# The output bias of the attention part: added in phase one to the group in place, or in phase two to the group loaded again

## The chip, the cores and the metric

The kernel runs on one core of one Trainium2 chip. The metric is the device time of one execution in microseconds (us); the median of several runs counts.

## The reference

The input x has 128 batches of 64 rows and 1024 columns, float32. Each batch has an id of 0 to 15 which chooses its weights. Cut to what matters:

```python
def cond(x, weights, ids):            # weights[ids]: 64 x 64 for each batch
    return einsum('bct,bcd->bdt', x, weights[ids])
def attn(x, Wqkv, bqkv, Wo, bo):      # d = 256, one head
    q, k, v = (x @ Wqkv + bqkv) split in three
    return softmax(q @ k.T / 16) @ v @ Wo + bo
def cond2(x, ids, weight):            # weight[ids]: 1024 x 1024 for each batch
    return einsum('bsi,boi->bso', x, weight[ids])
def ffn(y, W, b, A, B, gate_w, gate_b):
    # y @ W.T + b, and a product of low rank (8, 16, 32 or 64), the rank
    # chosen for each row by the largest of four gate scores
x = x + attn(cond(x), ...)            # phase one; bo is the output bias
x = x + ffn(cond2(x), ...)            # phase two
```

The change is about `bo`, which has one value for each of the 1024 columns.

## The kernel before

Every float32 operand of a product is split into a float16 "hi" part and a float16 "lo" part (the rest), and three products (hi hi, hi lo, lo hi) stand for one. ScalarE (ACT) makes the hi parts, VectorE (DVE) the lo parts, TensorE (PE) multiplies. SyncE (SP) and GpSimd (POOL) issue the transfers. There is no scheduler: each engine has its own program, written out in order, and waits on semaphores.

Batches go in pairs and two pairs make a group, so there are 32 groups. `xr` is a ring of four groups in SBUF, with x stored as columns on partitions: a chunk m of 128 columns of a group is a tile of 128 x 256. `i` counts two groups, `u` is the group in it, `q` the pair in it (0 to 3), and `j = q % 2` the pair in its group.

**Phase one** (to about 810 us) loads a group of x, does the attention pair by pair (`a_step`), and while the next group is at work finishes the one before: ScalarE adds `bo` to the eight chunks (`out_chunks`, L768 to L780; in `a_step` it is called through `oo`), PE multiplies the eight chunks of the output projection (`out_products`), and VectorE adds each product (`residual`, L1062 to L1071). The semaphore `s_ft` says that a chunk has its bias, `s_res` that it has its product. SP then stores the group to `x1` in memory. ScalarE and VectorE also split the 64 units of the weights `w2` for phase two (`unit_hi` L749, `unit_lo` L992), which SP loads through `stage`.

**Phase two** has the batches in another order, sorted by id, so that the big weights are loaded once each. SP loads a group of `x1` into the ring, two groups ahead. A step of it (`b_step`, one pair) is, on PE: four sets of `cond2` (`cond_set`, t = 0 to 3, L1513 and L1515), with the gate of the pair before (L1528, L1530) behind the first; then at j = 1 two products of the ffn for this group (`ffn_early`), at j = 0 the other five and the low rank products for the group before (`ffn`, L1587 to L1604). The ffn is a Strassen scheme of seven products, which needs sums T1 to T4 of the quarters of y.

For each set, `y_set` copies and adds on both engines in turn: ScalarE L875, VectorE L1218, ScalarE L877 (y hi), VectorE L1221 (y lo). The split of the next pair (`x_hi` L724 on ScalarE, `x_lo` L1037 on VectorE) stands between two sets. At j = 1 follow `t_add` (L1231 to L1241), `t_hi` (L882) and `t_lo` (L1246); then ScalarE adds the ffn bias to the group's eight chunks (`out_chunks` with `phase_b`, L780) and copies the first product (`first_product`, L902), which `first_sum` (L1110) adds. At j = 0 VectorE works on the gate (`gating`, up to L1302, which makes the two halves of the tile `mhl`), ScalarE copies its transpose (`middle_copy`, L896), and VectorE adds the products (`sums`, L1085 and L1091).

What PE waits for in `ffn`, in its order:

```python
wait(pe, s_u1, i, 2, u + 1)                        # first_product
product(i, u, S2, T2, yps).then_inc(s_f, 1)
transposes(i, u)                                   # waits for gating
product(i, u, S1, T1, xps, stop=False)
lora(i, u, 1, *bl[1], xps).then_inc(s_f, 1)        # waits for middle_copy
summed(i, u, 2)                                    # first L1085 of sums
product(i, u, S3, T3, yps).then_inc(s_f, 1)
```

Of the kernel before, what the change touches and what calls it, by code (L numbers as in the profile page):

```python
# [28 lines left out]
K = T // P  # L29
# [38 lines left out]
def wait(eng, sem, i, a, b):  # L68

    if isinstance(i, int):  # L70
        if a * i + b > 0:
            eng.wait_ge(sem, a * i + b)
    else:
        assert a + b > 0, "the first looped step would wait for nothing: peel it"
        eng.wait_ge(sem, a * i + b)


def build(nc, NB, x_in, ids_in, wc_in, wqkv_in, wo_in, w2_in, w_in, ag_in, bl_in, bias_in, gb_in, out, x1, ws, wk, wm):
    NP = NB // 2
# [10 lines left out]
    with ctx:  # L90
# [3 lines left out]
        def sem(name):  # L94
            return ctx.enter_context(nc.semaphore(name))
# [174 lines left out]
        s_bd, s_bdh = sem("lora_difference"), sem("lora_difference_hi")  # L270
        s_tf, s_th, s_tl = sem("t_summed"), sem("t_hi"), sem("t_lo")
        s_u1, s_sum = sem("first_product_copied"), sem("out_quarter_summed")
        s_f, s_ft, s_res = sem("out_chunk_done"), sem("residual_biased"), sem("out_chunk_residual")

        s_turn_sp, s_turn_dve, s_turn_pool = sem("sp_turns"), sem("dve_turns"), sem("pool_turns")
# [441 lines left out]
        def _(act):  # L717
            Copy, Iden = ACT.Copy, ACT.Identity

            def x_hi(i, q, phase_b=False):  # L720

                x_ready(act, i, q, phase_b)
                for b in range(2):
                    last = nc.scalar.activation(split_view(q, b, 0), batch_view(i, q, b), Copy, scale=SX)  # L724
                last.then_inc(s_xh, 1)
# [39 lines left out]
                act.wait_ge(s_bd, 1)  # L765
                nc.scalar.activation(bd_h[:, :], bdf, Copy, scale=SW).then_inc(s_bdh, 1)

            def out_chunks(i, u, ms, phase_b=False):  # L768


                n0 = FA if phase_b else 0
                b0 = B_F if phase_b else B_O
                for m in ms:
                    x_ready(act, i, 2 * u + 1, phase_b)
                    split = (NP if phase_b else 0) + 2 * u + 2
                    wait(act, s_xl, i, 4, split)
                    if phase_b and m == 0:
                        act.sem_inc(s_turn_act, 1)
                    ring = chunk_view(2 * i + u, m)
                    nc.scalar.activation(ring, ring, Iden, bias=bias[:, b0 + m:b0 + m + 1]).then_inc(s_ft, 1)  # L780

            def z_hi(i, q):

# [8 lines left out]
            def a_step(i, q, last=False):  # L792
                u, j = q // 2, q % 2
                before = group_before(i, u)

                def oo(n):
                    if before:
                        out_chunks(*before, out_share(q, n, last))
                    elif n % 2 == 1:
                        chunk_hi(K + 2 * q + n // 2)  # L800

                end = last and q == 3
                if end:
                    oo(0)
                else:
                    unit_hi(i, q, (0,))
                    oo(0)
                wait(act, s_qk, i, 4, q + 1)
                for c in range(4):
                    e = nc.scalar.activation(qkh[:, c, :], qk_block(q % 2, c), Iden, bias=biasq[:, c:c + 1])  # L810
                    if c % 2 == 1:
                        e.then_inc(s_qkh, 1)
                unit_hi(i, q, (0,) if end else (1, 2))
                if end:
                    oo(1)
                wait(act, s_sm, i, 4, q + 1)
                nc.scalar.activation(ex[:, :], sm[:, :], ACT.Exp, bias=soft[:, 0:1], scale=-1.0,
                                     accum_out=soft[:, 1:2]).then_inc(s_e, 1)
                if end:
                    oo(2)  # L820
                else:
                    unit_hi(i, q, (3,))
                if not (last and q >= 2):
                    x_hi(i, q + 2)
                wait(act, s_t, i, 4, q + 1)
                nc.scalar.copy(pth[:, :], chps[:, 0:P]).then_inc(s_pth, 1)
                if end:
                    unit_hi(i, q, (1, 2))
                if end:
                    oo(3)  # L830
                else:
                    oo(1)
                    oo(2)
                wait(act, s_u, i, 4, q + 1)
                nc.scalar.activation(uh[:, :], chps[:, 0:P], Copy, scale=SU / (SC * SP)).then_inc(s_uh, 1)
                if end:
                    unit_hi(i, q, (3,))
                else:
                    oo(3)
                    z_hi(i, q + 1)  # L840
                wait(act, s_o, i, 4, q + 1)
                for c in range(2):
                    e = nc.scalar.activation(oh[:, u, c, j * P:(j + 1) * P], chps[:, c * P:(c + 1) * P], Iden,
                                             bias=biasq[:, 4 + c:5 + c])
                e.then_inc(s_oh, 1)
                block_hi(i, q)
                if isinstance(i, int) and i == 0 and q >= 2:
                    chunk_hi(K + 2 + q)
                    if q == 3:
                        lora_hi()  # L850
# [13 lines left out]
                a_body(i)  # L864
            a_body(IA - 1, last=True)

            out_chunks(IA - 1, 1, range(K))


            def y_set(i, q, t):  # L870

# [32 lines left out]
            def b_step(i, q, first=False, last=False):  # L904
                u, j = q // 2, q % 2
                pi, pu = (i, 0) if u == 1 else (i - 1, 1)
                y_set(i, q, 0)
                if q > 0:
                    gate_copy(i, q - 1)
                elif not first:  # L910
                    gate_copy(i - 1, 3)
                before = not (first and u == 0)
                if j == 0 and before:
                    gate_exp(pi, pu)
                y_set(i, q, 1)
                if j == 1:
                    t_hi(i, u, 0)
                if not (last and q == 3):
                    x_hi(i, q + 1, phase_b=True)
                y_set(i, q, 2)  # L920
                y_set(i, q, 3)
                if j == 0 and before:
                    middle_copy(pi, pu)
                if j == 1:
                    for n in range(1, 4):
                        t_hi(i, u, n)
                    out_chunks(i, u, range(K), phase_b=True)
                    first_product(i, u)

            def b_body(i, first=False, last=False):  # L930
                for q in range(4):
                    b_step(i, q, first, last)

            x_hi(0, 0, phase_b=True)
            act.wait_ge(s_wps, 16 * IA)
            b_body(0, first=True)
# [9 lines left out]
        def _(dve):  # L946
# [115 lines left out]
            def residual(i, u, ms):  # L1062


                for m in ms:
                    wait(dve, s_ft, i, 16, 8 * u + m + 1)
                    wait(dve, s_f, i, 16, 8 * u + m + 1)
                    ring = chunk_view(2 * i + u, m)
                    v.scalar_tensor_tensor(out=ring, in0=wops[m % 2][:, 0:2 * P].rearrange("p (b s) -> p b s", b=4),
                                           scalar=1.0 / (SO * SW), in1=ring, op0=ALU.mult,  # L1070
                                           op1=ALU.add).then_inc(s_res, 1)  # L1071
# [32 lines left out]
                assert done[0] == NSUM  # L1104

            def first_sum(i, u):
                wait(dve, s_ft, i, 16, FA + 8 * u + 8)
                wait(dve, s_u1, i, 2, u + 1)
                ring = quarter_cols(2 * i + u, 0, 0)
                v.tensor_tensor(ring, ring, us[:, :].rearrange("p (b n) -> p b n", b=2), ALU.add).then_inc(s_sum, 1)  # L1110
# [193 lines left out]
            def b_step(i, q, first=False, last=False):  # L1304
                u, j = q // 2, q % 2
                pi, pu = (i, 0) if u == 1 else (i - 1, 1)
                before = not (first and u == 0)
                y_set(i, q, 0)
                if q > 0:
                    gate_sum(i, q - 1)  # L1310
                elif not first:
                    gate_sum(i - 1, 3)
                if j == 0 and before:
                    gating(pi, pu, 1)
                y_set(i, q, 1)
                if j == 0 and before:
                    gating(pi, pu, 2)
                if j == 1:
                    t_add(i, u, 0)
                if not (last and q == 3):  # L1320
                    for b in range(2):
                        x_lo(i, q + 1, b, phase_b=True)
                if j == 1:
                    t_lo(i, u, 0)
                y_set(i, q, 2)
                y_set(i, q, 3)
                if j == 1:
                    for n in range(1, 4):
                        t_add(i, u, n)
                    for n in range(1, 4):  # L1330
                        t_lo(i, u, n)
                    first_sum(i, u)
                elif before:
                    sums(pi, pu)
# [347 lines left out]
```

## Time and profile before

| | |
|---|---|
| median of 3 runs | 2225.84 us (2224.99 to 2226.59) |
| the profiled execution, its time | 2228.29 us |
| its span in the trace | 2226.7 us |
| PE busy | 2180.9 us, 98% |
| PE weight loads (PEld) busy | 1949.3 us, 88% |
| VectorE (DVE) busy | 1456.7 us, 65% |
| ScalarE (ACT) busy | 1069.6 us, 48% |
| granted clock of TensorE, mean | 0.995 |

The span runs from the first to the last instruction; the execution's own time lies 1.6 us above it. Busy shares are means over stages that are unlike each other, so the prediction reads the stages apart.

### The profile page before, as it was taken

What the parts mean: (1) busy time and instruction counts of PE and PEld (TensorE: products, weight loads), DVE (VectorE), ACT (ScalarE), POOL (GpSimd) and SP (SyncE); (2) the same over time, 40 slices, a digit from 0 to 9 for tenths busy, and PEclk for the clock granted to TensorE, in tenths of its full rate; (3) what the DMA queues carried; (4) which work ended last, traced back from release to release, by engine and by line L of the source; (5) the groups of instructions that cost most, each with busy time, mean ns of one, the idle gap of its engine ahead of it and who ended that gap; (6) DMA issues with size and microseconds to landing.
All of it is one profiled execution on the core that took longest, in us unless ns stands there. A gap on an engine that the chain in (4) does not pass through costs nothing.

```text
span 2226.7 us, 90088 instructions
## 1 busy us (share of the span) xinstructions
PE 2180.9 (98%) x35930; PEld 1949.3 (88%) x35930; DVE 1456.7 (65%) x3685; ACT 1069.6 (48%) x2707; POOL 60.5 (3%) x128
## 2 busy tenths in 40 slices
PE   6999999999999989999999999999999999999998
PEld 3677776777776769999999999999999999999998
DVE  6888888888888855655555555555555555555555
ACT  5777777777777743323332332233233323332332
POOL 3000000000000000000000000000000000000000
PEclk9999999999999999999999999999999999999999
DMA  7788788887788792314133133113323314331303
GB/s 251 254 314 292 278 315 285 297 297 279 275 296 287 261 376 95 116 40 154 40 116 130 64 116 116 59 59 116 116 73 125 112 44 150 116 116 59 116 22 115
DMA packets 162923, 375.24 MB, mean 169 GB/s; under 512 B 63073, under 2 KB 80609, under 8 KB 132705
## 3 DMA queue, kind: packets, MB, share of 16 engines
q1 hardware_dynamic: 152544, 298.73, 37.7%
q0 software_dynamic: 10112, 72.36, 8.7%
q8 instruction: 241, 3.95, 0.7%
q14 instruction: 26, 0.20, 0.0%
HBM read 228.95 MB, written 142.08 MB: 167 GB/s over the span
## 4 chain that ended last, share of the span: by engine, by line
PE 89%; DMA 4%; SPq 2%; DVE 2%; issue 2%; ACT 1%; DVEq 0%; ACTq 0%
PE bank L1513 21%; PE bank L1403 17%; PE bank L1515 11%; PE bank L1558 9%; PE bank L1559 9%; PE bank L1560 9%; DMA stage<-w_in 3%; PE bank L1360 3%; PE bank L1362 3%; PE bank L1361 3%; PE bank L1528 1%; PE bank L1573 1%; PE bank L1574 1%; PE bank L1530 1%; DVE over L1139 0%
## 5 line engine op out<-in xcount | busy, mean ns | idle before, releaser
L1513 PE MATMUL bank<-xs,w 128*128 128x128 f16 x8192 | 625.4, 219 | 3.2 <-DVE xs L1037 1.9
L1403 PE MATMUL bank<-w,xs 128*128 128x512 f16 (+1 forms) x3072 | 555.9, 328 | 2.7 <-DVE w L1045 2.7
L1513 PEld LDWEIGHTS bank<-xs,w 128*128 128x128 f16 x8192 | 475.9, 98 | 3.8 <-issue 3.7
L1403 PEld LDWEIGHTS bank<-w,xs 128*128 128x128 f16 x3072 | 289.8, 98 | 164.9 <-issue 6.9
L1515 PE MATMUL bank<-xs,w 128*128 128x64 f16 x8192 | 406.3, 193 | 0.5 <-issue 0.4
L1558 PE MATMUL bank<-y,wf 128*128 128x128 f16 x2048 | 349.6, 220 | 2.0 <-ACT us L902 2.0
L1559 PE MATMUL bank<-y,wf 128*128 128x128 f16 x2048 | 349.5, 219 | 0.0
L1560 PE MATMUL bank<-y,wf 128*128 128x128 f16 x2048 | 349.5, 219 | 0.0
L875 ACT ACTIVATE over<-bank 128x256 f32<-128x256 f32 x256 | 96.0, 375 | 525.5 <-PE bank L1515 525.5
L1515 PEld LDWEIGHTS bank<-xs,w 128*128 128x128 f16 x8192 | 336.1, 98 | 0.8 <-issue 0.7
L877 ACT CAST y<-over 128x256 f16<-128x256 f32 x256 | 103.7, 405 | 282.9 <-DVE over L1218 282.9
L780 ACT ACTIVATE xr<-xr,bias (+1 forms) x512 | 227.3, 499 | 0.0
L1218 DVE SCALAR_TENSOR_TENSOR over<-bank,over 128x256 f32<-128x256 f32 x256 | 107.7, 421 | 165.0 <-ACT over L875 165.0
L1037 DVE SCALAR_TENSOR_TENSOR xs<-xr,xs 128x512 f16<-128x512 f16 (+1 forms) x256 | 170.4, 687 | 64.3 <-ACT xs L724 60.2
L1558 PEld LDWEIGHTS bank<-y,wf 128*128 128x128 f16 x2048 | 200.9, 98 | 2.3 <-ACT us L902 2.1
L1560 PEld LDWEIGHTS bank<-y,wf 128*128 128x128 f16 x2048 | 200.9, 98 | 0.0
L1559 PEld LDWEIGHTS bank<-y,wf 128*128 128x128 f16 x2048 | 200.9, 98 | 0.0
L1085 DVE SCALAR_TENSOR_TENSOR xr<-bank,xr 128x512 f32 (+1 forms) x160 | 110.7, 692 | 128.4 <-PE bank L1574 120.9
L1221 DVE TENSOR_TENSOR y<-over,y 128x256 f16<-128x256 f32 x256 | 109.0, 426 | 120.5 <-ACT y L877 120.5
L1558 PE MATMUL bank<-y,stage 128*128 128x128 f16 x1024 | 173.2, 219 | 0.0
L1560 PE MATMUL bank<-y,stage 128*128 128x128 f16 x1024 | 173.2, 219 | 0.0
L1559 PE MATMUL bank<-y,stage 128*128 128x128 f16 x1024 | 173.2, 219 | 0.0
(185 smaller groups left out, 4003.6 us busy)
## 6 DMA issues: line engine op xcount, KB each, us to landing
w<-ws POOLq DMA_DIRECT2D x68, 1024.0 KB, 7.0
stage<-w_in SPq DMA_DIRECT2D x64, 1024.0 KB, 8.1
ws<-wf SPq DMA_DIRECT2D x64, 1024.0 KB, 6.0
xr<-x_in SPq DMA_DIRECT2D x31, 1024.0 KB, 9.3
x<-xr SPq DMA_DIRECT2D x31, 1024.0 KB, 4.4
xr<-x SPq DMA_DIRECT2D x124, 256.0 KB, 3.8
out<-xr SPq DMA_DIRECT2D x124, 256.0 KB, 2.3
wk<-y SPq DMA_DIRECT2D x16, 448.0 KB, 5.5
```

The lines of the kernel that those rows point to most:

```text
L780: nc.scalar.activation(ring, ring, Iden, bias=bias[:, b0 + m:b0 + m + 1]).then_inc(s_ft, 1)
L877: nc.scalar.copy(y_half(q % 2, t, 0), y_sum(q % 2, t)).then_inc(s_yh, 1)
L1037: e = v.scalar_tensor_tensor(out=split_view(q, b, 1), in0=batch_view(i, q, b), scalar=SX, in1=split_view(q, b, 0), op0=ALU.mult, op1=ALU.s ...
L1085: v.scalar_tensor_tensor(out=to, in0=bank_n[:, :].rearrange("p (b n) -> p b n", b=2), scalar=1.0 / (SX * SW), in1=to, op0=ALU.mult, op1=AL ...
L1218: v.scalar_tensor_tensor(out=y_sum(q % 2, t), in0=src[:, :, 0, :], scalar=1.0 / SW, in1=tt[:, t % 2, :, :], op0=ALU.mult, op1=ALU.add).the ...
L1221: v.tensor_tensor(y_half(q % 2, t, 1), y_sum(q % 2, t), y_half(q % 2, t, 0), ALU.subtract).then_inc(s_yl, 1)
L1403: e = mm(zps[q % 2][h][:, 0:hi - lo], lhs, rhs[:, k, lo:hi], start=(k == 0 and lhs is a and rhs is wq_h), stop=(k == K - 1 and lhs is b))
L1513: mm(both, hi[:, k, c], x_k, start=(k == 0), stop=False)
L1515: e = mm(y_m[:, at], lo[:, k, c], x_pair[:, k, at], start=False, stop=(k == K - 1))
L1558: mm(to, hi, yh, start=(m == 0 and k == 0), stop=False)
L1559: mm(to, hi, yl, start=False, stop=False)
L1560: e = mm(to, lo, yh, start=False, stop=(stop and m == 3 and k == 3))
```

## The change

The bias `bo` is no longer added in phase one: `out_chunks` is gone from `a_step` and from the end of phase one, and `residual` no longer waits for it; `x1` in memory holds x without `bo`. In phase two a new function `first_biases` adds `bo` to a group after it was loaded and before it is split. It does so for the next group within the step j = 1, four chunks behind `t_hi` and four behind the third y set. The split of the next group's first pair moves from behind the second y set to behind the third, on both engines, and waits on the new semaphore `s_bo`. The split of a group's second pair (at j = 0) stays. The ffn bias stays where it was.

```diff
@@ x_hi (ScalarE)
                 x_ready(act, i, q, phase_b)
+                if phase_b:
+                    wait(act, s_bo, i, 16, 8 * (q // 2) + 8)
+                    act.sem_inc(s_turn_act, 1)
@@ new on ScalarE; out_chunks keeps only the ffn bias
+            def first_biases(i, u, ms):
+                for m in ms:
+                    if m == 0:
+                        x_ready(act, i, 2 * u, True)
+                        act.sem_inc(s_turn_act, 1)
+                        x_ready(act, i, 2 * u + 1, True)
+                        act.sem_inc(s_turn_act, 1)
                     ring = chunk_view(2 * i + u, m)
+                    nc.scalar.activation(ring, ring, Iden, bias=bias[:, B_O + m:B_O + m + 1]).then_inc(s_bo, 1)
@@ a_step (ScalarE), and behind phase one
                 def oo(n):
-                    if before:
-                        out_chunks(*before, out_share(q, n, last))
-                    elif n % 2 == 1:
+                    if not before and n % 2 == 1:
                         chunk_hi(K + 2 * q + n // 2)
-            out_chunks(IA - 1, 1, range(K))
@@ b_step (ScalarE)
                 if j == 1:
                     t_hi(i, u, 0)
-                if not (last and q == 3):
+                more = not (last and q == 3)
+                if more and j == 1:
+                    first_biases(*((i, 1) if u == 0 else (i + 1, 0)), range(0, 4))
+                if more and j == 0:
                     x_hi(i, q + 1, phase_b=True)
                 y_set(i, q, 2)
+                if more and j == 1:
+                    first_biases(*((i, 1) if u == 0 else (i + 1, 0)), range(4, 8))
+                    x_hi(*((i, 2) if u == 0 else (i + 1, 0)), phase_b=True)
                 y_set(i, q, 3)
@@ before phase two's first step (ScalarE)
+            first_biases(0, 0, range(K))
             x_hi(0, 0, phase_b=True)
@@ residual (VectorE)
-                    wait(dve, s_ft, i, 16, 8 * u + m + 1)
                     wait(dve, s_f, i, 16, 8 * u + m + 1)
@@ b_step (VectorE)
-                if not (last and q == 3):
+                if j == 0:
                     for b in range(2):
                         x_lo(i, q + 1, b, phase_b=True)
                 if j == 1:
                     t_lo(i, u, 0)
                 y_set(i, q, 2)
+                if j == 1 and not (last and q == 3):
+                    for b in range(2):
+                        x_lo(i, q + 1, b, phase_b=True)
                 y_set(i, q, 3)
```

How the instructions stand. ScalarE in phase one, from the first unit split of a step to the split of x (L749 is the unit split, L780 the bias, L810 the hi parts of q and k, L817 the exponential, L724 the split of x); before:

```order
L749 ACTIVATE wf<-stage 128x512
L780 ACTIVATE xr<-xr,bias 128x4x64
L810 ACTIVATE over<-bank,biasq 128x128 x4
L749 ACTIVATE wf<-stage 128x512 x2
L817 ACTIVATE over,soft<-over,soft 128x128
```

And with the change, where the same lines are L753, L817, L753 and L824:

```order
L753 ACTIVATE wf<-stage 128x512
L817 ACTIVATE over<-bank,biasq 128x128 x4
L753 ACTIVATE wf<-stage 128x512 x2
L824 ACTIVATE over,soft<-over,soft 128x128
L753 ACTIVATE wf<-stage 128x512
```

The bias between the unit split and the hi parts of q and k is gone.

ScalarE in phase two, a step j = 1 from the second y set on (L875 and L877 are one y set, L882 is `t_hi`, L724 `x_hi`, L780 the ffn bias, L902 `first_product`); before:

```order
L875 ACTIVATE over<-bank 128x256
L877 CAST y<-over 128x2x128
L882 CAST y<-over 128x4x128
L724 ACTIVATE xs<-xr 128x8x64 x2
L875 ACTIVATE over<-bank 128x256
L877 CAST y<-over 128x2x128
L875 ACTIVATE over<-bank 128x256
L877 CAST y<-over 128x2x128
L882 CAST y<-over 128x4x128 x3
L780 ACTIVATE xr<-xr,bias 128x4x64 x8
L902 ACTIVATE us<-bank 128x512
```

With the change (L880 and L882 are one y set, L887 is `t_hi`, L781 `first_biases`, L728 `x_hi`, L789 the ffn bias, L907 `first_product`):

```order
L882 CAST y<-over 128x2x128
L887 CAST y<-over 128x4x128
L781 ACTIVATE xr<-xr,bias 128x4x64 x4
L880 ACTIVATE over<-bank 128x256
L882 CAST y<-over 128x2x128
L781 ACTIVATE xr<-xr,bias 128x4x64 x4
L728 ACTIVATE xs<-xr 128x8x64 x2
L880 ACTIVATE over<-bank 128x256
L882 CAST y<-over 128x2x128
L887 CAST y<-over 128x4x128 x3
L789 ACTIVATE xr<-xr,bias 128x4x64 x8
L907 ACTIVATE us<-bank 128x512
```

Four biases stand where the split stood, and four more and the split stand between the third and the fourth y set.

VectorE in the same step, from `t_add` on (L1231 is `t_add`, L1037 `x_lo`, L1246 `t_lo`, L1218 and L1221 a y set, L1235 the next `t_add`); before:

```order
L1231 TENSOR_TENSOR over<-over 128x512
L1037 SCALAR_TENSOR_TENSOR xs<-xr,xs 128x8x64 x2
L1246 TENSOR_TENSOR y<-over,y 128x4x128
L1218 SCALAR_TENSOR_TENSOR over<-bank,over 128x256
L1221 TENSOR_TENSOR y<-over,y 128x2x128
L1218 SCALAR_TENSOR_TENSOR over<-bank,over 128x256
L1221 TENSOR_TENSOR y<-over,y 128x2x128
L1235 TENSOR_TENSOR over<-over 128x512
```

With the change (L1242 is `t_add`, L1257 `t_lo`, L1229 and L1232 a y set, L1049 `x_lo`, L1246 the next `t_add`):

```order
L1242 TENSOR_TENSOR over<-over 128x512
L1257 TENSOR_TENSOR y<-over,y 128x4x128
L1229 SCALAR_TENSOR_TENSOR over<-bank,over 128x256
L1232 TENSOR_TENSOR y<-over,y 128x2x128
L1049 SCALAR_TENSOR_TENSOR xs<-xr,xs 128x8x64 x2
L1229 SCALAR_TENSOR_TENSOR over<-bank,over 128x256
L1232 TENSOR_TENSOR y<-over,y 128x2x128
L1246 TENSOR_TENSOR over<-over 128x512
```

The `x_lo` pair moved from ahead of the third y set to ahead of the fourth.

## Rows read from the trace of the kernel before

**Rows 1.** Busy time by stretch: PE, PEld, DVE, ACT, POOL, granted clock, DMA share, GB/s.

```profile
...
200.00:400.00 200.00, 198.13 (x1740) 140.72 (x1739) 169.11 (x443) 153.12 (x394) 1.07 (x2) 1.00 0.83 296
1200.00:1500.00 300.00, 300.00 (x6238) 300.00 (x6236) 168.82 (x418) 97.62 (x247) 5.81 (x11) 1.00 0.25 91
792.50:795.50 3.00, 3.00 (x19) 2.33 (x18) 2.33 (x8) 1.53 (x4) 1.24 (x3) 0.50 0.72 216
```

**Rows 2.** PE's waits in 840 to 2200 us: total, times, longest.

```profile
PE bank L1513 <- issue: 0.2, 1, 0.2
```

**Rows 3.** PE's waits in 100 to 780 us.

```profile
PE bank L1360 <- DVE over L1139: 6.6, 15, 0.5
```

**Rows 4.** ScalarE in order of time, phase one: start, duration, instruction, [idle before].

```profile
335.80 0.63 ACT L749 ACTIVATE wf<-stage 128x512 f16<-128x512 f32 x1 [1.53 <-DMA stage<-w_in]
336.34 0.49 ACT L780 ACTIVATE xr<-xr,bias  x1
336.73 1.12 ACT L810 ACTIVATE over<-bank,biasq 128x128 f16<-128x128 f32 x4
```

**Rows 5.** ScalarE in order of time, phase two, one group.

```profile
1316.77 1.15 ACT L724 ACTIVATE xs<-xr 128x512 f16 x2
...
1324.86 3.30 ACT L780 ACTIVATE xr<-xr,bias  x8
...
1328.06 0.57 ACT L902 ACTIVATE us<-bank 128x512 f32<-128x512 f32 x1
...
1332.16 0.38 ACT L875 ACTIVATE over<-bank 128x256 f32<-128x256 f32 x1
...
1333.03 0.40 ACT L877 CAST y<-over 128x256 f16<-128x256 f32 x1 [0.49 <-DVE over L1218]
...
1333.34 1.15 ACT L724 ACTIVATE xs<-xr 128x512 f16 x2
...
1339.64 0.37 ACT L896 COPY mT<-bank 128x256 f16<-128x256 f16 x1
```

**Rows 6.** VectorE in order of time, same stretch.

```profile
1318.13 1.29 DVE L1037 SCALAR_TENSOR_TENSOR xs<-xr,xs 128x512 f16<-128x512 f16 x2 [1.92 <-ACT xs L724]
...
1319.35 0.68 DVE L1246 TENSOR_TENSOR y<-over,y 128x512 f16<-128x512 f32 x1
...
1321.18 0.42 DVE L1218 SCALAR_TENSOR_TENSOR over<-bank,over 128x256 f32<-128x256 f32 x1
...
1322.41 0.68 DVE L1235 TENSOR_TENSOR over<-over 128x512 f32<-128x512 f32 x1
...
1336.04 0.29 DVE L1302 TENSOR_TENSOR mhl<-mf,mhl 128x128 f16<-128x128 f32 x1
...
1340.11 0.68 DVE L1085 SCALAR_TENSOR_TENSOR us<-bank,us 128x512 f32<-128x512 f32 x1
...
1341.03 0.69 DVE L1091 TENSOR_TENSOR xr<-xr,us 128x512 f32 x1 [0.23 <-DVE us L1085]
```

**Rows 7.** PE in order of time, same stretch.

```profile
1324.47 0.33 PE L1513 MATMUL bank<-xs,w 128*128 128x128 f16 x3
...
1338.75 0.28 PE L1537 MATMUL bank<-ident,mhl 128*128 128x128 f16 x2
...
1341.55 0.22 PE L1573 MATMUL bank<-mT,bl_h 128*128 128x128 f16 x1
...
1341.99 0.22 PE L1558 MATMUL bank<-y,stage 128*128 128x128 f16 x1
```

**Rows 8.** All engines' waits in 840 to 2200 us.

```profile
DVE xr L1110 <- ACT us L902: 83.2, 31, 2.7
```

**Rows 9.** ScalarE and VectorE in order of time, between the phases.

```profile
804.93 1.14 ACT L724 ACTIVATE xs<-xr 128x512 f16<-128x512 f32 x2
...
810.30 1.28 DVE L1037 SCALAR_TENSOR_TENSOR xs<-xr,xs 128x512 f16<-128x512 f32 x2
```

**Rows 10.** PE in order of time, end of phase one.

```profile
792.33 0.37 PE L1360 MATMUL bank<-over,w 128*128 128x256 f16 x1 [1.28 <-DVE xr L1069]
```

More of the change, by code:

```diff
@@ L272, in build @@
         s_u1, s_sum = sem("first_product_copied"), sem("out_quarter_summed")
+        s_bo = sem("output_biased")
         s_f, s_ft, s_res = sem("out_chunk_done"), sem("residual_biased"), sem("out_chunk_residual")
@@ L766, in lora_hi, with out_chunks @@
                 nc.scalar.activation(bd_h[:, :], bdf, Copy, scale=SW).then_inc(s_bdh, 1)
-            def out_chunks(i, u, ms, phase_b=False):
-                n0 = FA if phase_b else 0
-                b0 = B_F if phase_b else B_O
+            def first_biases(i, u, ms):
                 for m in ms:
[L774 to L777, printed above, removed]
+                    if m == 0:
+                        x_ready(act, i, 2 * u, True)
+                        act.sem_inc(s_turn_act, 1)
+                        x_ready(act, i, 2 * u + 1, True)
                         act.sem_inc(s_turn_act, 1)
                     ring = chunk_view(2 * i + u, m)
-                    nc.scalar.activation(ring, ring, Iden, bias=bias[:, b0 + m:b0 + m + 1]).then_inc(s_ft, 1)
+                    nc.scalar.activation(ring, ring, Iden, bias=bias[:, B_O + m:B_O + m + 1]).then_inc(s_bo, 1)
+            def out_chunks(i, u, ms):
+                wait(act, s_xl, i, 4, NP + 2 * u + 2)
+                act.sem_inc(s_turn_act, 1)
+                for m in ms:
+                    ring = chunk_view(2 * i + u, m)
+                    nc.scalar.activation(ring, ring, Iden, bias=bias[:, B_F + m:B_F + m + 1]).then_inc(s_ft, 1)
             def z_hi(i, q):
@@ L926, in b_step @@
                         t_hi(i, u, n)
-                    out_chunks(i, u, range(K), phase_b=True)
+                    out_chunks(i, u, range(K))
                     first_product(i, u)
@@ L1106, in first_sum @@
             def first_sum(i, u):
-                wait(dve, s_ft, i, 16, FA + 8 * u + 8)
+                wait(dve, s_ft, i, 16, 8 * u + 8)
                 wait(dve, s_u1, i, 2, u + 1)
```

## The prediction

> **What bounds the kernel now.** I read the busy times by stretch first, then PE's waits in each phase, then one group of phase two in order of time on the three engines. The stretches [rows 1] say that there are two kernels in one. In phase one PE is busy 198.13 of 200 us, ScalarE 153.12: PE bounds, with 1.87 us of idle time in some four turns of the loop. In phase two PE is busy 300.00 of 300 us, its weight loads too, ScalarE 97.62: there is no idle time on PE at all, so nothing that ScalarE saves there can shorten it, and whatever comes late for PE is a loss.
>
> The waits agree. From 840 to 2200 us PE has one wait of 0.2 us [rows 2]. From 100 to 780 us it has one kind of wait, 15 times, 6.6 us together or 0.44 each, always for the lo parts of q and k (L1139) [rows 3]. That happens once in each turn of the loop over `i`, and the rows on ScalarE show why [rows 4]: the unit split L749 waited 1.53 us for its load, and behind it stand the bias L780 and then L810, which makes the hi parts that L1139 needs.
>
> **The change, term by term.**
>
> *Phase one, a gain of 5.9 us.* The change takes 256 biases from ScalarE there. On the path lies one in each turn: the bias between L749 and L810 starts at 336.34, L810 at 336.73, so L810 starts 0.39 us sooner [rows 4] and PE's wait of 0.44 shrinks by that: 15 x 0.39 = 5.9 us. The bounds are 0 (the load comes later by what the turn gets shorter) and 6.6 (the whole wait goes). I take 5.9, since the load is issued behind work that PE's own pace sets. The other biases are off the path, as PE waits for nothing else [rows 3]; so is the wait that `residual` loses. The transfers are the same in number, size and order on SP and POOL: 0.
>
> *Between the phases, 0.* The eight biases of the last group of phase one, which ran just ahead of the first split, are replaced by the eight of the first group of phase two. The split L724 starts at 804.93 and takes 1.14, so it ends at 806.07; its partner L1037 starts at 810.30, held by the last residuals on VectorE [rows 9]. The cover is 4.2 us; the eight biases themselves take 3.3, so even twice the work would fit.
>
> *Phase two, a loss of 49.6 us.* Here ScalarE gets eight more biases in each group, in a step j = 1, and two waits with them. I walk through the group of the rows with the new order. One bias costs 0.40 us of ScalarE: eight start from 1324.86 and L902 follows at 1328.06, 3.20 / 8 [rows 5].
>
> - The first bias takes the place of L724, 1316.77 [rows 5]. Four of them end in a free ScalarE at 1318.37, where the third y set's L875 starts.
> - From L875 to L877 it is 0.87 (1332.16 to 1333.03), and what stands behind L877 starts 0.31 later (1333.34) [rows 5]. VectorE is no longer held by `x_lo` there. So L877 is at 1319.24 and the second four biases start at 1319.55, the last of them at 1320.75; with its duration, 0.49 [rows 4], it is done at 1321.24.
> - The split now waits until the last bias is done. An engine that waits for its own result is not shown on ScalarE; on VectorE L1091 waits for L1085 and starts 0.23 us after its end [rows 6]. Between nothing and 0.23 I take 0.10: the split starts at 1321.34.
> - From L724 to L1037 it is 1.36 (1316.77 to 1318.13), and from L1037 to the instruction behind 1.22 (1318.13 to 1319.35) [rows 5, 6]. So `x_lo` starts at 1322.70, and the fourth set's L1218 behind it at 1323.92. Before, that L1218 started at 1321.18 [rows 6]: it is 2.74 us late.
>
> PE needs `x_lo` for its next step at 1324.47 [rows 7]; it ends at 1322.70 + 1.29 = 1323.99. So the moved split itself still comes in time, by 0.5 us. But what stands behind it on both engines is late by 2.74, and no row of it there names a wait for PE [rows 5, 6]: L1235, the `t_hi`, the eight ffn biases, `first_product`, the next step's y sets and the gate are a chain of ScalarE and VectorE only. That it lags behind PE already, in each group, shows in `first_sum`, which waits for `first_product` 31 times, 83.2 us, never more than 2.7 [rows 8].
>
> At the end of the chain PE waits in the order of `ffn` [rows 6, 7]:
>
> - its transposes at 1338.75 need L1302, which ends at 1336.33: slack 2.42, so PE loses 0.32;
> - its low rank product at 1341.55 needs L896, which ends at 1340.01 [rows 5, 7]: slack 1.54, so 1.20 is lost up to there;
> - its third product at 1341.99 needs the first L1085, which ends at 1340.79: slack 1.20, so 1.54 is lost up to there, the three losses being one and the same delay.
>
> With some 0.05 for the signals this is 1.6 us in each group. After that PE has its own work of the group, VectorE waits for it again, and the next group starts from the same point; the loss is not made up. 31 groups have a next one: 31 x 1.6 = 49.6 us.
>
> The bounds: with no price for the wait and the signals the delay is 2.64 and the loss 1.44 in a group, 44.6 us; with 0.23 for the wait, and as much again for the new register work and the signals, it is 2.87 + 0.23 - 1.20 = 1.9, 59 us.
>
> *The sum.* -5.9 + 49.6 = 43.7 us. On the profiled execution's own 2228.29 us this gives 2272 us. That execution is 2.45 us above the median of 2225.84, so for the median I say 2225.84 + 43.7 = 2269.5, that is 2270 us.
>
> **The clock, a row and a rule.** Small idle spells could also cost clock. At 792.33 PE had been idle for 1.28 us [rows 10], and from 792.5 to 795.5 the granted clock was 0.50, the lower level, 1.2 GHz [rows 1]; before and in phase two it is 1.00, the 2.4 GHz level. In phase one the wait of 0.44 in each turn leaves it at 1.00 [rows 1, 3]. The new idle time is 1.6 us in three pieces (0.3, 0.9 and 0.3 us), the first two 2.8 us of products apart and the last two 0.44 [rows 7]. Each piece is nearer to 0.44 than to 1.28, so I count nothing for it.
>
> The Trainium skill, "TensorE: Matmul & The Clock Gate", section "A second HAM failure mode: psum-queue depth-cycling", says that groups of matmuls with small idle spells between them can make the clock go down and up in each round, each time at a cost. By that rule the loss would be nearly twice mine; by the phase one rows it is mine. It is the third rival below.
>
> **The rivals.**
>
> 1. *Faster: the chain absorbs the biases.* ScalarE is idle for two thirds of phase two [rows 1], and the third y set comes sooner since `x_lo` is out of its way. If the lateness at the fourth set's L1218 stays under 1.2 us, the least slack of the three, PE never waits and only phase one's gain is left: 2225.84 - 5.9 = 2220 us. Against it: the biases stand in line with the sets, and the walk gives 2.74, more than twice that.
> 2. *No change that can be measured.* A measurement of this kernel tells about 0.2%, 4.5 us, from no change. For this the loss must be near the gain: a lateness of 1.2 to 1.5 us. It would need 1.3 us of ScalarE's work to disappear, about three biases. I see nothing for that but an error in the walk.
> 3. *Slower still: the clock falls in each group.* 3 us at the lower level is 1.5 us of work lost; 31 x 1.5 = 46 more, 2316 us. For it stands the row at 792, against it the waits of phase one.
> 4. *The moved split itself comes late.* Its slack is 0.5 us. If its wait costs 0.5 more than I took, PE stops at the start of the step j = 0 too. That is not added to the sum: PE then comes later to `ffn` by as much as the chain does. It only raises the delay, which is in the upper bound.
>
> **How the numbers follow.** The forecast, a loss of 1.4 to 1.9 us in each group, has a chance of 0.83; its own range is 2225.84 + 44.6 - 6.6 = 2264 to 2225.84 + 59 - 0 = 2285 us. Rival 1 has 0.06, rival 2 has 0.05, rival 3 has 0.06. Rival 4 is part of the forecast. The walk is one chain of a dozen steps, read from one group, so I widen the range to 2252 to 2292, a delay between 2.2 and 3.5 us. Slower by over 0.2% then has 0.83 + 0.06 = 0.89, within 0.2% 0.05, faster 0.06.
>
> **What the profile after would show.** PE's wait for L1139 in phase one gone or near 0.05 each. PE waits in phase two, in each of 31 groups, for the gate's halves, for the copy of their transpose and for the first of `sums`, together 1.6 us, so each group takes that much longer. `first_sum` waits as before; L1218 of the fourth set some 2.7 us later in the group. The clock at 1.00 in phase two. The prediction is wrong if PE stays at 300.00 of 300 us there, if PE waits for `x_lo` instead, if the three waits are more than 2 us, or if phase one keeps its 15 waits.

## The result, and the profile after

The changed kernel takes 2267.53 us (median of 3 runs, 2266.96 to 2268.33) where the kernel before takes 2225.84: a ratio of 1.0188, 95% interval 1.0174 to 1.0201. That is 41.7 us slower; 43.7 us were forecast. The profiled execution takes 2266.96 us, its span is 2265.3 us, 38.6 us longer than the span of before. The two figures differ by 3.0 us because the profiled execution of before lies 2.45 us above its median and that of after 0.57 us below its own.

In the changed kernel all lines stand lower: `x_hi` is L728, the new biases L781, the ffn bias L789, `middle_copy` L901, `first_product` L907; `x_lo` L1049, the second instruction of a y set L1229, the first of `sums` L1096, the last of the gate L1313; on PE the scores are L1374, the sets L1527, the transposes L1551, the products L1572 to L1574, the low rank products L1587 and L1588.

The same two stretches as in [rows 1], with the same columns:

```profile
200.00:400.00 200.00, 199.79 (x1752) 141.84 (x1750) 170.75 (x449) 128.45 (x330) 1.07 (x2) 1.00 0.84 298
1200.00:1500.00 300.00, 292.60 (x6006) 289.01 (x6004) 166.14 (x412) 116.91 (x294) 6.33 (x12) 1.00 0.24 87
```

In phase one PE's idle time is down from 1.87 to 0.21 of 200 us and ScalarE's busy time from 153 to 128. Four of the 15 waits of [rows 3] lie in this stretch, so each shrinks by about 0.41 us and 0.05 is left of it. In phase two PE is idle for 7.4 of 300 us where it had been idle for nothing, and ScalarE is busier by 19 us. Both signs of the forecast are in these two rows.

PE's waits in phase two, from 840 to 2240 us (total, times, longest), which stand against the single 0.2 us of [rows 2]:

```profile
PE bank L1587 <- ACT mT L901: 18.2, 30, 0.7
PE bank L1551 <- DVE mhl L1313: 8.4, 30, 0.3
PE bank L1572 <- DVE us L1096: 5.0, 30, 0.2
```

They are the three that the prediction names: for the copy of the gate's transpose (L901), for the gate itself (L1313) and for the first of `sums` (L1096), 30 times each. PE's waits in phase one, from 100 to 780 us, against [rows 3]:

```profile
PE bank L1374 <- issue: 1.8, 1, 1.8
PE bank L1374 <- DVE over L1150: 1.2, 1, 1.2
```

Of the 15 waits for the lo parts of q and k the list names one; what is left of the others, some 0.05 us each by the busy time, is not in it. The other line, the profile's "issue", stands in the kernel before as well, just behind the end of this stretch:

```profile
783.32 0.22 PE L1360 MATMUL bank<-over 128*128 128x128 f16 x1 [1.95 <-issue]
```

### The profile page after: what moved, and what is told of

Read it like the earlier page. It is cut to its first block and busy times, and to the rows that moved or that the text cites. A ratio compares the mean times of both kernels' runs of the same rounds, so it can differ in the third digit from the quotient of the medians.

```text
span 2265.3 us, 89340 instructions
## 1 busy us (share of the span) xinstructions
PE 2192.5 (97%) x35930; PEld 1947.1 (86%) x35930; DVE 1461.3 (65%) x3685; ACT 1076.3 (48%) x2707; POOL 59.2 (3%) x128
## 5 line engine op out<-in xcount | busy, mean ns | idle before, releaser
L1527 PE MATMUL bank<-xs,w 128*128 128x128 f16 x8192 | 625.3, 219 | 2.3 <-DVE xs L1049 1.8
L1527 PEld LDWEIGHTS bank<-xs,w 128*128 128x128 f16 x8192 | 475.9, 98 | 2.8 <-issue 2.7
L1572 PE MATMUL bank<-y,wf 128*128 128x128 f16 x2048 | 348.1, 219 | 2.0 <-ACT us L907 2.0
L1574 PE MATMUL bank<-y,wf 128*128 128x128 f16 x2048 | 348.0, 219 | 0.0
L880 ACT ACTIVATE over<-bank 128x256 f32<-128x256 f32 x256 | 95.3, 372 | 487.1 <-PE bank L1529 487.1
L1229 DVE SCALAR_TENSOR_TENSOR over<-bank,over 128x256 f32<-128x256 f32 x256 | 107.7, 421 | 201.4 <-ACT over L880 201.4
L882 ACT CAST y<-over 128x256 f16<-128x256 f32 x256 | 103.6, 405 | 261.2 <-DVE over L1229 261.2
L1049 DVE SCALAR_TENSOR_TENSOR xs<-xr,xs 128x512 f16<-128x512 f16 (+1 forms) x256 | 170.2, 686 | 88.2 <-ACT xs L728 69.1
L1572 PEld LDWEIGHTS bank<-y,wf 128*128 128x128 f16 x2048 | 200.4, 98 | 2.3 <-ACT us L907 2.1
L1574 PEld LDWEIGHTS bank<-y,wf 128*128 128x128 f16 x2048 | 200.4, 98 | 0.0
L1232 DVE TENSOR_TENSOR y<-over,y 128x256 f16<-128x256 f32 x256 | 108.9, 425 | 120.5 <-ACT y L882 120.5
L1572 PE MATMUL bank<-y,stage 128*128 128x128 f16 x1024 | 173.5, 219 | 5.1 <-DVE us L1096 5.0
L1096 DVE SCALAR_TENSOR_TENSOR xr<-bank,xr 128x512 f32 (+1 forms) x160 | 110.6, 691 | 104.5 <-PE bank L1588 96.1
L753 ACT ACTIVATE wf<-stage 128x512 f16<-128x512 f32 x256 | 154.2, 634 | 44.9 <-DMA stage<-w_in 44.9
L1574 PE MATMUL bank<-y,stage 128*128 128x128 f16 x1024 | 173.2, 219 | 0.0
```

Source lines behind the costliest of these rows:

```text
L753: nc.scalar.activation(split_w[:, q % 2, 0, lo:hi], stage[:, q % 2, lo:hi], Copy, scale=SW).then_inc(s_wuh, 1)
L882: nc.scalar.copy(y_half(q % 2, t, 0), y_sum(q % 2, t)).then_inc(s_yh, 1)
L1049: e = v.scalar_tensor_tensor(out=split_view(q, b, 1), in0=batch_view(i, q, b), scalar=SX, in1=split_view(q, b, 0), op0=ALU.mult, op1=ALU.s ...
L1096: v.scalar_tensor_tensor(out=to, in0=bank_n[:, :].rearrange("p (b n) -> p b n", b=2), scalar=1.0 / (SX * SW), in1=to, op0=ALU.mult, op1=AL ...
L1229: v.scalar_tensor_tensor(out=y_sum(q % 2, t), in0=src[:, :, 0, :], scalar=1.0 / SW, in1=tt[:, t % 2, :, :], op0=ALU.mult, op1=ALU.add).the ...
L1232: v.tensor_tensor(y_half(q % 2, t, 1), y_sum(q % 2, t), y_half(q % 2, t, 0), ALU.subtract).then_inc(s_yl, 1)
```

## One group after, step by step

ScalarE in one group, in order of time (start, duration, instruction, and in brackets the idle time before it):

```profile
1326.27 1.70 ACT L781 ACTIVATE xr<-xr,bias  x4
...
1327.88 0.36 ACT L880 ACTIVATE over<-bank 128x256 f32<-128x256 f32 x1
...
1328.73 0.40 ACT L882 CAST y<-over 128x256 f16<-128x256 f32 x1 [0.49 <-DVE over L1229]
...
1329.04 1.70 ACT L781 ACTIVATE xr<-xr,bias  x4
...
1330.86 1.15 ACT L728 ACTIVATE xs<-xr 128x512 f16 x2
...
1351.90 0.36 ACT L901 COPY mT<-bank 128x256 f16<-128x256 f16 x1
```

VectorE in the same group:

```profile
1325.02 0.68 DVE L1242 TENSOR_TENSOR over<-over 128x512 f32<-128x512 f32 x1
...
1332.22 1.29 DVE L1049 SCALAR_TENSOR_TENSOR xs<-xr,xs 128x512 f16<-128x512 f16 x2 [2.63 <-ACT xs L728]
...
1333.44 0.42 DVE L1229 SCALAR_TENSOR_TENSOR over<-bank,over 128x256 f32<-128x256 f32 x1
...
1348.30 0.29 DVE L1313 TENSOR_TENSOR mhl<-mf,mhl 128x128 f16<-128x128 f32 x1
...
1352.37 0.68 DVE L1096 SCALAR_TENSOR_TENSOR us<-bank,us 128x512 f32<-128x512 f32 x1
```

The first bias takes the place of the old split, which stood at 1316.77 [rows 5], so this group lies 9.50 us later in its trace. With that added, the walk of the prediction says 1327.87 for the third set's first instruction, 1328.74 for its copy, 1329.05 for the second biases, 1330.84 for the split, 1332.20 for `x_lo` and 1333.42 for the fourth set on VectorE. The rows have 1327.88, 1328.73, 1329.04, 1330.86, 1332.22 and 1333.44. The lateness is 1333.44 - 9.50 - 1321.18 = 2.76 us, where the walk had 2.74. The wait for the last bias, the one price that no row of before had on ScalarE, is 0.12 us: the second four biases end at 1330.74 and the split starts at 1330.86. The changed `out_chunks` also waits once, and no longer ahead of each ffn bias; its eight biases take as long as before, 3.21 us from the first to `first_product` against 3.20.

PE in the same group, then its third product in the last group but one, and its last wait of the kernel:

```profile
1348.65 0.29 PE L1551 MATMUL bank<-ident,mhl 128*128 128x128 f16 x2 [0.23 <-DVE mhl L1313]
...
1352.32 0.23 PE L1587 MATMUL bank<-mT,bl_h 128*128 128x128 f16 x1 [0.70 <-ACT mT L901]
1352.38 0.22 PE L1588 MATMUL bank<-mT,bl_l 128*128 128x128 f16 x1
...
1353.11 0.23 PE L1572 MATMUL bank<-y,stage 128*128 128x128 f16 x1 [0.17 <-DVE us L1096]
...
2216.40 0.23 PE L1572 MATMUL bank<-y,stage 128*128 128x128 f16 x1 [0.17 <-DVE us L1096]
...
2245.59 0.23 PE L1572 MATMUL bank<-y,wf 128*128 128x128 f16 x1 [1.96 <-ACT us L907]
```

With the same 9.50 taken off, the transposes start 0.40 us late, the low rank product 1.27 and the third product 1.62, against 1338.75, 1341.55 and 1341.99 in [rows 7]; the forecast had 0.32, 1.20 and 1.54, and 1.6 with the signals. Each follows its releaser by 0.06 us: L1313 ends at 1348.59, L901 at 1352.26 and L1096 at 1353.05. The recorded idle times are smaller (0.23, 0.70, 0.17, together 1.10 for a loss of 1.62). The two low rank rows show why: the next matmul follows 0.06 us after the last, but each is recorded with 0.22 us, so a wait on PE hides 0.16 us behind the end of the matmul ahead of it. Three waits hide 0.5 us. The Trainium skill, "Perfetto Trace Analysis", section "Tensor Engine Instruction (MATMUL, LD_WEIGHTS)", says that the end of a TensorE instruction is computed and not observed; the rows fit that.

Where phase two starts on PE, after and before, with PE's third product in the last group but one of before and its last wait behind it:

```profile
805.42 0.62 PE L1527 MATMUL bank<-xs,w 128*128 128x128 f16 x8 [1.79 <-DVE xs L1049]
```

```profile
811.72 0.45 PE L1513 MATMUL bank<-xs,w 128*128 128x128 f16 x5 [1.87 <-DVE xs L1037]
...
2176.11 0.22 PE L1558 MATMUL bank<-y,stage 128*128 128x128 f16 x1
...
2205.30 0.23 PE L1558 MATMUL bank<-y,wf 128*128 128x128 f16 x1 [1.96 <-ACT us L902]
```

Phase two starts 811.72 - 805.42 = 6.30 us sooner. The kernel with only the split moved (below) shows how exact such a figure is: its phase one is that of before, and in its trace phase two starts at 811.03, 0.69 us sooner. From the start of phase two to the end of the span the kernel before takes 1415.0 us and the changed one 1459.9, so phase two loses 44.9 us.

- From the group above to the last but one there are 19 groups. From third product to third product the changed kernel needs (2216.40 - 1353.11) / 19 = 45.44 us for each, the kernel before (2176.11 - 1341.99) / 19 = 43.90: 1.54 us. This is a mean of two kinds of group: PE's transposes follow each other by 45.59 and 45.31 us in turn, where it was 43.87 before.
- The first group loses nothing. Its transposes carry no wait, and its third product starts 47.70 us after the start of phase two (47.72 before). After:

```profile
849.64 0.27 PE L1551 MATMUL bank<-ident,mhl 128*128 128x128 f16 x2
...
853.12 0.23 PE L1572 MATMUL bank<-y,stage 128*128 128x128 f16 x1
```

Before, with the first of `sums`:

```profile
856.20 0.27 PE L1537 MATMUL bank<-ident,mhl 128*128 128x128 f16 x2
...
856.43 0.68 DVE L1085 SCALAR_TENSOR_TENSOR us<-bank,us 128x512 f32<-128x512 f32 x1
...
859.44 0.22 PE L1558 MATMUL bank<-y,stage 128*128 128x128 f16 x1
```

Here the first of `sums` ended 2.33 us ahead of the third product (859.44 - 857.11), where the group of the prediction had a slack of 1.20. From this group's third product to that of the last but one, 30 groups, it is 1363.28 us after and 1316.67 before: 46.6 us, 1.55 in each.

- At the end both kernels wait 1.96 us for `first_product`. In the trace of before the granted clock then falls to the lower level, in the trace of after it does not (two microseconds each, before and after):

```profile
2206.00:2208.00 2.00, 2.00 (x21) 2.00 (x20) 1.49 (x10) 0.21 (x1) 0.00 (x0) 0.50 0.04 8
```

```profile
2246.00:2248.00 2.00, 2.00 (x39) 2.00 (x37) 1.52 (x9) 0.21 (x1) 0.00 (x0) 1.00 0.04 8
```

From the third product of the last group but one to the end of the span it is 2265.3 - 2216.40 = 48.9 us after; before, 2226.7 - 2176.1 = 50.6. These 1.7 us are in the changed kernel's favour in the two traces. No sign shows that the change has a part in them: the wait is the same, and of the nine traces of this case that have it the clock falls behind it in two. 46.6 - 1.7 is the 44.9 measured.

## The experiments

The theory is that of the prediction: phase one gains what one late bias in each turn costs PE, phase two loses by how much the chain behind the biases exceeds PE's least slack. The main rival is that the moved split makes the loss; others are that any bias costs PE its share, and that ScalarE's added time counts wherever it stands.

**The gain alone.** The kernel before without the biases of phase one, and with none in phase two; the waits of VectorE for them go too and are left out here.

```diff
-                    if before:
-                        out_chunks(*before, out_share(q, n, last))
-                    elif n % 2 == 1:
+                    if not before and n % 2 == 1:
@@
-            out_chunks(IA - 1, 1, range(K))
```

> The kernel before with the biases of phase one taken out and nothing added in phase two, the split at its old place; the output lacks the output bias. Theory (phase one gains what its one late bias in each turn costs PE, phase two is bounded by PE): about 6 us faster than before, 2220 us; PE's 15 waits for L1139 in phase one gone, PE with no wait in phase two. Rival (the gain of phase one is an accident of the run, or is given back between the phases): 2226 us, the same as before.

Measured: 2220.68 us, ratio 0.9972 (0.9962 to 0.9981), 6.2 us faster by the ratio (4.2 to 8.5). PE's waits in phase one, 100 to 780 us:

```profile
PE bank L1356 <- DVE over L1135: 2.1, 3, 1.2
PE bank L1356 <- issue: 1.8, 1, 1.8
```

The 15 waits of [rows 3] are down to 3 (the "issue" is that of before, at 783.32 there), and the gain is not given back between the phases.

**One bias of phase one.** All biases stay in phase one; only the one ahead of the hi parts of q and k moves behind them.

```diff
                     unit_hi(i, q, (0,))
-                    oo(0)
                 wait(act, s_qk, i, 4, q + 1)
...
+                if not end:
+                    oo(0)
                 unit_hi(i, q, (0,) if end else (1, 2))
```

> The kernel before with all biases kept in phase one and phase two untouched; in each step of phase one only the bias between the first unit split and the hi parts of q and k moves behind those hi parts. Theory (phase one gained because that one bias stood ahead of the hi parts in the step whose load comes late): PE's 15 waits for L1139 gone, about 6 us faster, 2220 us, as with all biases gone. Rival (the gain comes from ScalarE being freed of 256 biases, 128 us of its time): 2226 us, no change.

Measured: 2219.82 us, ratio 0.9972 (0.9962 to 0.9982). The stretch of [rows 1], and PE's waits in phase one:

```profile
200.00:400.00 200.00, 199.56 (x1751) 141.66 (x1749) 170.58 (x447) 155.71 (x397) 1.07 (x2) 1.00 0.84 297
```

```profile
PE bank L1361 <- issue: 2.3, 1, 2.3
PE bank L1361 <- DVE over L1140: 1.3, 3, 0.5
```

Of the 15 waits 3 are left, besides the "issue". ScalarE is as busy as before, 155.71 of 200 us, and by the ratio the whole gain is there, the same as with all biases gone. So the gain of the change in phase one is the place of one instruction in each step, not the 256 that were taken out.

**The move of the split alone.** The kernel before with the split behind the third y set on both engines and all biases where they were. ScalarE's half; VectorE's `x_lo` moves in the same way:

```diff
-                if not (last and q == 3):
+                if j == 0:
                     x_hi(i, q + 1, phase_b=True)
                 y_set(i, q, 2)
+                if j == 1 and not (last and q == 3):
+                    x_hi(i, q + 1, phase_b=True)
                 y_set(i, q, 3)
```

> The kernel before with only the split of the next group's first pair moved behind the third y set on both engines; all biases where they were. Theory (the loss is the lateness of the chain on ScalarE and VectorE, which the eight biases make): by the same walk the fourth set's L1218 comes 0.7 us sooner than before, so PE waits for nothing in phase two: 2226 us, the same as before. Rival (the moved split causes the loss, as it stands ahead of the fourth y set, or comes too late for PE's next step): slower, up to the 42 us of the change.

Measured: 2226.23 us, ratio 1.0001 (0.9991 to 1.0011): no change. PE's only wait from 840 to 2200 us:

```profile
PE bank L1520 <- issue: 0.7, 1, 0.7
```

The moved split makes no loss. It brings the fourth set forward, but by half of what was expected: from the first `t_add` of a group to the fourth set's first instruction on VectorE it is 5.31 us in this trace and 5.65 before, 0.34 us less and not 0.7. That the move is a help to the changed kernel shows in the reverse:

**The biases without the move of the split.** The changed kernel with all eight biases behind `t_hi`, and the split right behind them, ahead of the third set (ScalarE's half; `x_lo` goes back in the same way).

```diff
-                if more and j == 1:
-                    first_biases(..., range(0, 4))
-                if more and j == 0:
+                if j == 0:
                     x_hi(i, q + 1, phase_b=True)
+                elif not (last and q == 3):
+                    first_biases(..., range(K))
+                    x_hi(..., phase_b=True)
                 y_set(i, q, 2)
-                if more and j == 1:
-                    first_biases(..., range(4, 8))
-                    x_hi(..., phase_b=True)
                 y_set(i, q, 3)
```

> The changed kernel with all eight biases behind t_hi and the split right behind them, ahead of the third y set, so that only the biases were moved to phase two. Theory: the third set's L1218 then waits for the split and the first t_lo, the fourth set's is 3.4 us late instead of 2.77, the loss 2.25 us in each group: 2225.8 - 6.3 + 70 = 2289 us; the move of the split saves some 20 us. Rival (the moved split adds to the loss): below 2267 us.

Measured: 2289.0 us, ratio 1.0272 (1.0255 to 1.0289), where 2289 us was worked out. PE's waits in phase two for the gate, its transpose and the first of `sums`, and its stretch:

```profile
PE bank L1545 <- DVE mhl L1310: 27.8, 30, 1.0
PE bank L1581 <- ACT mT L901: 18.2, 30, 0.7
PE bank L1566 <- DVE us L1093: 5.1, 30, 0.2
```

```profile
1200.00:1500.00 300.00, 288.10 (x5933) 284.53 (x5930) 163.72 (x412) 119.85 (x301) 6.33 (x12) 1.00 0.24 86
```

The wait for the gate has grown from 8.4 to 27.8 us, the other two stand as they were: they only add what is left behind the first. The idle time of 11.9 of 300 us, in pieces of up to 1.0 us, leaves the clock at 1.00.

**The dose.** Four biases in phase two, all behind `t_hi`; then six, two of them behind the third set. The counts that the split waits for change with them and are left out here.

```diff
-                    first_biases(..., range(4, 8))      # four biases: left out
+                    first_biases(..., range(4, 6))      # six biases
```

> The changed kernel with only the first four of the eight biases in phase two (behind t_hi), none behind the third y set; four of the eight chunks lack the output bias. Theory (a loss only where the lateness exceeds the least slack of 1.2 us): the walk gives a lateness of 0.95 us, so no loss in phase two and the gain of phase one: 2220 us. Rival (each bias costs PE its share, half the biases half the loss): 24 us of loss in phase two, 2243 us.

> The changed kernel with four biases behind t_hi and two behind the third y set; two of the eight chunks lack the output bias. Theory (lateness less slack): 0.80 us less of lateness than with eight biases, so the loss falls from 1.58 to about 0.8 us in each group, 31 x 0.8 = 24 us, with the gain of phase one: 2225.8 - 6.3 + 24 = 2243 us. Rival (loss in proportion): 6/8 of 48 us, 2255 us.

Measured: 2220.58 us with four, ratio 0.9975 (0.9965 to 0.9985); 2244.21 us with six, ratio 1.0077 (1.006 to 1.0094). With eight it is 2267.53. So the first four cost nothing, the next two 23.6 us and the last two 23.3. PE's waits in phase two with six biases (besides two of "issue", 1.1 us):

```profile
PE bank L1587 <- ACT mT L901: 7.6, 28, 0.3
PE bank L1572 <- DVE us L1096: 4.9, 29, 0.2
```

The wait for the gate is gone, whose slack of 2.42 us is now more than the lateness; those with slacks of 1.54 and 1.20 are still there. That is a threshold, as the walk has it, and not a share for each bias.

The traces show the lateness itself. From the first `t_add` of a group to the fourth set's first instruction on VectorE it is 5.65 us before; with four biases it is 0.93 us more, with six 1.97, with eight 2.77, and 3.42 with eight and the split not moved. Over the 2220.58 us with four, the other three lose 0.79, 1.56 and 2.28 us in each of 30 groups. Lateness less loss is 1.18, 1.21 and 1.14 us: the least slack of 1.20 that the prediction read in the trace of before.

**The same work in another place.** The changed kernel with the eight biases at the end of the step j = 0, behind the copy of the gate's transpose, and the split back at its old place (both engines, left out here).

```diff
                 if j == 0 and before:
                     middle_copy(pi, pu)
+                if j == 0 and not (last and q == 2):
+                    first_biases(*((i, 1) if u == 0 else (i + 1, 0)), range(K))
```

> The changed kernel with all eight biases of the next group at the end of the step j = 0, behind the copy of the gate's transpose, where ScalarE of the changed kernel idles for 13 us in each group; the split is back behind the second y set. Theory (what costs is the place in the chain, not ScalarE's time): no PE wait in phase two and the gain of phase one, 2220 us, below both kernels. Rival (3.2 us more of ScalarE work in each group costs PE something wherever it stands): above 2226 us.

Measured: 2220.18 us, ratio 0.9964 (0.995 to 0.9979): below both kernels, with the full output. Its stretch in phase two, and ScalarE at the new place:

```profile
1200.00:1500.00 300.00, 300.00 (x6237) 300.00 (x6235) 167.54 (x404) 122.42 (x307) 4.77 (x9) 1.00 0.24 87
```

```profile
1291.35 0.37 ACT L901 COPY mT<-bank 128x256 f16<-128x256 f16 x1
1291.61 3.30 ACT L781 ACTIVATE xr<-xr,bias  x8
1306.08 0.38 ACT L880 ACTIVATE over<-bank 128x256 f32<-128x256 f32 x1 [11.16 <-PE bank L1524]
```

ScalarE is busy 122 of 300 us, more than in the changed kernel, and PE waits for nothing in this stretch. Behind the biases ScalarE still idles for 11.2 us in that group.

**The far end of the chain.** The changed kernel with the new biases and the split left where they are; only the eight ffn biases, which are old work, move from the end of the step j = 1 to the end of the step j = 0.

```diff
                 if j == 0 and before:
                     middle_copy(pi, pu)
+                if j == 0:
+                    out_chunks(i, u, range(K))
@@
-                    out_chunks(i, u, range(K))
                     first_product(i, u)
```

> The changed kernel with the new biases and the split left where they are; only the eight ffn biases, old work at the end of the step j = 1, move to the end of the step j = 0. Theory (one chain from the third y set to the first of sums): the 3.2 us taken out at its far end outweigh the lateness of 2.77 us, so PE waits for nothing in phase two: 2220 us. Rival (the loss is made between the y sets of the step j = 1, by their own lateness or by the split): still about 2267 us.

Measured: 2219.57 us, ratio 0.9965 (0.995 to 0.9979). Its stretch in phase two:

```profile
1200.00:1500.00 300.00, 300.00 (x6237) 300.00 (x6235) 168.09 (x403) 123.18 (x307) 4.75 (x9) 1.00 0.24 86
```

VectorE there, the first `t_add` of a group and the fourth set's L1230:

```profile
1310.49 0.68 DVE L1243 TENSOR_TENSOR over<-over 128x512 f32<-128x512 f32 x1
...
1318.90 0.42 DVE L1230 SCALAR_TENSOR_TENSOR over<-bank,over 128x256 f32<-128x256 f32 x1
```

From the one to the other it is 8.41 us, in the changed kernel 1333.44 - 1325.02 = 8.42. The y sets are just as late, and yet there is no loss. So the lateness there costs nothing by itself; what counts is the sum of the chain up to `ffn`.

## Why the prediction was right, and where its terms were off

- *Phase one, 5.9 us:* 6.3 in the traces, 6.2 by the ratio of the kernel with the gain alone. The mechanism is shown by the one bias that was moved, and the term of 0.39 us in a turn by the 0.41 of the stretch of [rows 1]. That the sum comes so close has some luck in it: phase two of the same phase one started 0.69 us apart in two traces, and in the last turn the load came so late that PE's wait grew, from 0.30 us before to 1.18 (last section). The upper bound of 6.6 us was taken from recorded idle time, and so too low: with 0.16 us hidden in each wait it would have been 9 us.
- *Between the phases, 0:* no run shows a loss there; the start of phase two moved by phase one's gain and no more.
- *The lateness, 2.74 us:* 2.76. The wait for the last bias was guessed at 0.10 and is 0.12.
- *The loss in a group, 1.6 us:* 1.55 on the mean over 30 groups, 1.62 in the group shown.
- *31 groups alike, 49.6 us:* this term was too large. The slack was read from one group in the middle; the first group of phase two has more of it and loses nothing, so 30 groups lose, 46.6 us, 3.0 less than forecast. With the 1.7 us of the clock at the end it is the 44.9 us measured.
- *The sum, 43.7 us:* 38.6 in the two traces and 41.7 by the medians. The nearness of 2270 to 2267.53 us is thus in part luck, as the three runs of before had a median 2.45 us below the execution from which the rows were read.
- *The clock:* it stays at 1.00 in phase two with idle pieces of up to 0.7 us in each group. The row of phase one was the better guide, and what the Trainium skill says of small idle spells in another kernel ("TensorE: Matmul & The Clock Gate", "A second HAM failure mode: psum-queue depth-cycling") did not come about here, nor with pieces of up to 1.0 us.
- *The rivals:* the chain doesn't absorb eight biases, but it absorbs four, as the threshold of 1.2 us says. The moved split comes in time: PE has no wait for `x_lo` in phase two.

## What to carry to other kernels

An engine that is busy a third of the time can have little room where its work is one link of a chain with another engine: here it was 1.2 us in a group of 44. So read the slack at the place where the bound engine waits, in its own order, and compare it with the lateness at the place of the edit. Below the least slack an added instruction was free here; above it each one cost its full 0.4 us, in every group but the first. Look then for the stretch in which the added engine waits for the bound one: there the same eight biases were free, and the gain of the change stayed.

## What the runs showed that was not expected

A wait on PE costs 0.16 us more than its recorded idle time, since matmuls that follow each other by 0.06 us are recorded with 0.22: the three waits of phase two add up to 31.6 us in the list of waits, for a loss of 46.6 us.

Behind the same wait of 1.96 us near the end the granted clock fell to 0.50 in the trace of before and stayed at 1.00 in that of after.

ScalarE waits longer for its loads in phase one now that the biases are out of its way (total, times, longest, from 100 to 780 us; before and after):

```profile
ACT wf L749 <- DMA stage<-w_in: 22.9, 17, 1.6
```

```profile
ACT wf L753 <- DMA stage<-w_in: 30.1, 29, 2.7
```

PE notices the longest of them. Behind it stands the one wait of 1.2 us that is left for the lo parts of q and k; in the same step before, PE waited 0.30 us. So the prediction's lower bound, a load that comes later, took part of the gain in one step. After, and then before:

```profile
761.91 0.63 ACT L753 ACTIVATE wf<-stage 128x512 f16<-128x512 f32 x1 [2.67 <-DMA stage<-w_in]
...
764.27 0.23 PE L1374 MATMUL bank<-over 128*128 128x128 f16 x1 [1.18 <-DVE over L1150]
```

```profile
770.02 0.23 PE L1360 MATMUL bank<-over 128*128 128x128 f16 x1 [0.30 <-DVE over L1139]
```
